# Who makes the low half of the second up-projection weight: GpSimd or VectorE

**Profile.** How to read it: one execution, slowest core, us unless ns; L and a number is a source line. 1 busy time by engine, 2 the same in 40 slices (tenths; PEclk the granted TensorE clock), 3 DMA queues, 4 the chain that set the end, 5 groups by cost and what they waited for, 6 DMA issues and landing times.

```text
span 480.1 us, 7529 instructions
## 1 busy us (share of the span) xinstructions
PE 364.1 (76%) x2293; PEld 295.8 (62%) x2294; DVE 227.5 (47%) x436; ACT 175.7 (37%) x300; POOL 152.0 (32%) x66
## 2 busy tenths in 40 slices
PE   0049087597498489787488999289999899979992
PEld 0046065375375366565477888278888688868882
DVE  0033626557736924935227243063646363654444
ACT  0214414343434433324352322353634453643230
POOL 0025200300210110010002764765638726672042
PEclk9999778599579659659599999799999799989998
DMA  8799400000110010040411233778266837480044
GB/s 126 154 276 381 175 0 2 0 2 0 33 40 0 7 63 12 16 149 5 140 49 42 72 60 23 251 235 274 94 219 202 284 114 253 139 294 25 22 133 146
DMA packets 34709, 54.14 MB, mean 113 GB/s; under 512 B 3770, under 2 KB 27664, under 8 KB 34692
## 3 DMA queue, kind: packets, MB, share of 16 engines
q1 hardware_dynamic: 28508, 44.64, 30.6%
q0 software_dynamic: 3232, 5.50, 4.4%
q10 hardware_dynamic: 2952, 3.79, 2.3%
HBM read 42.41 MB, written 10.34 MB: 110 GB/s over the span
## 4 chain that ended last, share of the span: by engine, by line
PE 43%; DVE 14%; POOL 10%; DMA 10%; ACT 8%; issue 7%; SPq 4%; ACTq 3%; POOLq 0%; DVEq 0%
PE pS L496 21%; PE pV L496 13%; POOL w_parts L448 5%; POOL xs L468 4%; PE pT L496 4%; DMA raw<-in_W 3%; ACT xn L802 3%; DVE pr L1179 3%; DMA row_d<-rows_sb 2%; PE pT L734 2%; DMA bo_b<-in_bo 2%; ACTq L898 2%; SPq L321 2%; POOL yg L486 1%; DMA raw<-in_w1s 1%
## 5 line engine op out<-in xcount | busy, mean ns | idle before, releaser
L448 POOL TENSOR_TENSOR w_parts<-raw,w_parts 128x2048 f32 (+1 forms) x20 | 100.5, 5049 | 54.9 <-ACT w_parts L831 54.9
L496 PE MATMUL pS<-w_parts,xT_hi 128*128 (+1 forms) x352 | 103.9, 419 | 18.2 <-DVE xT_lo L1109 18.2
L496 PEld LDWEIGHTS pS<-w_parts,xT_hi 128*128 128x128 f32 x352 | 67.5, 201 | 32.0 <-issue 19.3
L496 PE MATMUL pV<-w_parts,hT_hi 128*128 (+1 forms) x352 | 67.1, 289 | 1.2 <-DVE hT_lo L1121 1.2
L922 ACT ACTIVATE gl<-pS 128x512 f32<-128x512 f32 x44 | 26.2, 596 | 90.6 <-PE pS L496 90.6
L496 PE MATMUL pS<-w_parts,xT_lo 128*128 (+1 forms) x176 | 57.7, 411 | 0.0
L496 PEld LDWEIGHTS pV<-w_parts,hT_hi 128*128 128x128 f32 x352 | 53.6, 189 | 1.8 <-DVE hT_lo L1121 1.5
L1116 DVE TENSOR_TENSOR hid<-pS,gl 128x512 f32<-128x512 f32 x44 | 30.2, 687 | 46.1 <-ACT gl L922 46.1
L831 ACT ACTIVATE w_parts<-raw 128x2048 f32 (+1 forms) x20 | 38.3, 1913 | 32.9 <-DMA raw<-in_W 24.2
L496 PE MATMUL pV<-w_parts,hT_lo 128*128 (+1 forms) x176 | 49.1, 279 | 0.0
L1121 DVE TENSOR_TENSOR hT_lo<-pT,hT_hi 128x512 fp32r<-128x512 f32 x44 | 30.1, 686 | 30.2 <-ACT hT_hi L1007 28.5
(11 more groups left out here) (167 smaller groups left out, 534.9 us busy)
## 6 DMA issues: line engine op xcount, KB each, us to landing
raw<-in_W SPq DMA_DIRECT2D x24, 1024.0 KB, 5.3
ys<-y_sb SPq DMA_DIRECT2D x20, 128.0 KB, 2.7
xr<-xs SPq DMA_DIRECT2D x19, 128.0 KB, 2.7
raw<-in_w1s SPq DMA_DIRECT2D x2, 1024.0 KB, 7.8
raw<-in_w2s SPq DMA_DIRECT2D x2, 1024.0 KB, 9.6
raw<-in_w3s SPq DMA_DIRECT2D x2, 1024.0 KB, 13.0
xs<-zero POOLq DMA_DIRECT2D x1, 2048.0 KB, 12.9
img<-in_x SPq DMA_DIRECT2D x6, 288.0 KB, 9.6
```

The source lines that it names most:

```text
L448: pool.tensor_tensor(lo, raw[m][:, :], hi.bitcast(F32), ALU.subtract).then_inc(s["w12_lo"], 1)
L496: return pe.matmul(o, l, r, start=start, stop=stop)
```

**Timings so far.**

| | before |
|---|---|
| time, median of 3 runs | 479.18 us (478.69 to 479.96) |
| span of the profiled execution | 480.1 us |
| PE (matmul) busy | 364.1 us, 76% |
| DVE (VectorE) busy | 227.5 us, 47% |
| ACT (ScalarE) busy | 175.7 us, 37% |
| POOL (GpSimd) busy | 152.0 us, 32% |
| POOL, low halves of the up-projections (L448, 20 of them) | 100.5 us busy, 5049 ns mean |
| chain that ended last, by engine | PE 43%, DVE 14%, POOL 10%, DMA 10%, ACT 8%, issue 7% |

**Reference program.**

```python
def geglu(x, w1, w2, w3):
    return jax.nn.gelu(x @ w1, approximate=False) * (x @ w2) @ w3
xf = x.reshape(-1, C)                        # 1104 x 256
shared = geglu(xf, w1s, w2s, w3s)            # 256 -> 1024 -> 256
idx = jnp.argmax(xf @ Wg, axis=-1)           # one of 8 experts
for e in range(N_EXPERTS):
    y = geglu(xf, W1[e], W2[e], W3[e])
    final = final + jnp.where((idx == e)[:, None], y, 0.0)
return (shared + final).reshape(B, T, C)
```

**Patch.** From the first routed expert on, the low half of the second up-projection weight (`w2`) is made by VectorE, at the end of the slot in which ScalarE makes its high half; POOL makes that of the first (`w1`) alone. For the shared expert's first use POOL still makes both. The common semaphore `w12_lo` becomes two, `w1_lo` and `w2_lo`, so each raw buffer's load waits for its own low half.

```diff
             def load_weights(k, m, again=False):
-                if m < 2:
-                    sp.wait_ge(s["w12_lo"], 2 * k - 1 + m)
-                else:
-                    sp.wait_ge(s["w3_lo"], k)
+                sp.wait_ge(s[f"w{m + 1}_lo"], k)
...
             def lower(k, m, slot):
...
-                pool.tensor_tensor(lo, raw[m][:, :], hi.bitcast(F32), ALU.subtract).then_inc(s["w12_lo"], 1)
+                pool.tensor_tensor(lo, raw[m][:, :], hi.bitcast(F32), ALU.subtract).then_inc(s[f"w{m + 1}_lo"], 1)
...
             with pool.Fori(1, AGAIN + 1) as k:
                 lower(k, 0, bass.ds(k % RING, 1))
-                lower(k, 1, bass.ds(k % RING, 1))
...
             def weights_ready(k):
                 pe.wait_ge(s["w12_hi"], 2 * k + 2)
-                pe.wait_ge(s["w12_lo"], 2 * k + 2)
+                pe.wait_ge(s["w1_lo"], k + 1)
+                pe.wait_ge(s["w2_lo"], k + 1)
...
+            def lower2(k):
+                w2 = slice(WCOLS, 2 * WCOLS)
+                if isinstance(k, int):
+                    lo, hi = w_lo[:, k % RING, w2], w_hi[:, k % RING, w2]
+                else:
+                    lo, hi = (w[:, bass.ds(k % RING, 1), w2].rearrange("p a n -> p (a n)") for w in (w_lo, w_hi))
+                dve.wait_ge(s["w12_hi"], 2 * k + 2)
+                dve.tensor_tensor(lo, raw[1][:, :], hi.bitcast(F32), ALU.subtract).then_inc(s["w2_lo"], 1)
...
             slot(2, route)
+            lower2(1)
             with dve.Fori(3, EARLY - 2) as t:
                 slot(t)
             slot(EARLY - 2, lambda: split3(1))
             slot(EARLY - 1)
+            lower2(2)
...
             with dve.Fori(EARLY, nt) as t:
...
                     at["split"] = dve.value_load(tab[0:1, bass.ds(t - EARLY + SPLIT3, 1)], min_val=0, max_val=AGAIN)
+                    at["split12"] = dve.value_load(tab[0:1, bass.ds(t - EARLY + SPLIT12, 1)], min_val=0, max_val=AGAIN)
...
                 slot(t, split_next, look)
+                with dve.If(at["split12"] > 0):
+                    lower2(at["split12"])
```

More of the change, by code:

```diff
@@ L286, in build @@
             "pick_ok count_mm count_ok route rows_ok tab_ok row_st row_in scattered "
-            "w12_hi w12_lo w3_hi w3_lo "
+            "w12_hi w1_lo w2_lo w3_hi w3_lo "
             "xr_in x_tr x_hi x_lo "
```

**Outcome.** The kernel now needs 4.0% more time.

The change makes the kernel slower by 4.05%: 499.80 us (median of 4 runs, 499.39 to 500.62) against 479.57 us (median of 4, 478.69 to 480.85); the ratio is 1.0405, with a 95% interval of 1.0362 to 1.0447. The profiled execution has a span of 498.8 us (480.1 before).

The account below looks back on a forecast made before the run. TensorE was taken to set the pace in the routed stage, save for three load stalls. Lone switches 6.2 us, late ones 3 us, less 1 us from an earlier load, sum to about +8 us: 487 us, within 481 to 491.5.

Parts of the forecast that it names:

- VectorE and POOL exclude each other on these operations: On 128x2048 subtractions the two engines seem to hold each other up: POOL's took 2.2 us longer just behind VectorE's.
- `hT_lo` comes 3.1 us late: At the switch at 339.87: POOL holds until about 346.6, VectorE's subtraction ends at 348.9, hT_lo at 349.6, wanted at 346.50.
- a lone switch costs those 3.1 us and no more: Routed slots: two expert switches that stand alone pay the 3.1 us delay of hT_lo in full, 6.2 us together.
- three switches on slots that run late cost 1 us each: Routed slots: three expert switches fall on slots already late and pay an estimated 1 us each, 3 us.
- two switches followed by a starved stretch absorb the delay: Routed slots: at two expert switches the stall that follows, engines waiting for a weight load, absorbs the delay.
- such a stretch hangs on POOL's first low half: At neighbouring switches the first raw buffer's load waits for this operation (6.75 us), then takes 5.10; three stalls stay.
- the stage ahead of the routed slots gains 1 us: Before the first routed slots, an earlier load of the second raw buffer gives back an estimated 1 us.
- The sum of about +8 us: Whole kernel: 6.2 us and 3 us lost at switches, 1 us given back; 487 us predicted, slower 0.83.
- The strongest rival that was named: Engines don't hold each other up; earlier second load takes some 1.7 us from three stalls; about 476 us; faster 0.1.
- Its 0.4 us for the place of the subtraction alone: Without engines holding each other up, hT_lo comes only 0.4 us late at five switches.

**Why the prediction was right about the wait and too low on what it costs.**

The main cause of the 20 us: at the switches of experts VectorE's new subtraction stands in front of the low half of the hidden tile (`hT_lo`) and waits there until POOL's own low half of the first weight ends. It takes up to 4.58 us in place of 2.29; TensorE then idles for up to 3.4 us, and its granted clock falls to 0.50 for the work behind the longer waits. With the subtraction cut to 64 columns the kernel was 0.7% slower than before, in place of 4.05%; with POOL's operation cut to 64 columns it took 484.22 us in its one run, beside 482.13; with both cut it took 480.90 us beside 482.36, and the two switches that stand alone took 18.78 us each, as before, in place of 23.88 and 25.13.

- That VectorE and POOL exclude each other on these operations: right. VectorE's subtraction started at 349.53 us, POOL's ended at 351.90, and the subtraction ended 2.1 us after that. Cut to 64 columns it still lasted 2.50 us, until POOL was done; with POOL's cut instead it took 2.29 us. The Trainium skill, "SBUF — State Buffer", section "Who interferes with whom", says that a VectorE instruction with two SBUF inputs contends with a GpSimd instruction that reads SBUF, and that whichever comes first keeps the shared ports for its whole length. The trace agrees with both: VectorE's subtraction for the third weight, which started 30 ns ahead of POOL's, kept its 2.29 us while POOL's took 6.75; and the 128x512 products with an input in PSUM kept their 0.68 us while POOL ran.
- That `hT_lo` comes 3.1 us late: right, TensorE waited 3.26 and 3.32 us at the two lone switches (those with two slots until the next).
- That a lone switch costs those 3.1 us and no more, 6.2 us for the two: this is the step that failed. They cost 5.0 and 6.3 us, 11.4 together. The term ended with the wait and left out the work behind it: the down stage (the matmuls with the third weight) ran at a granted clock of 0.50 (1.2 of 2.4 GHz) and took 2.92 us in place of 1.36, and at the second switch the up stage behind it (the matmuls with the first two) 4.21 in place of 2.77. With the subtraction cut to 64 columns the wait was 1.25 us, the clock stayed at 1.00, and the down stage behind it took 1.68 us. The profile before had shown the price of the clock: behind a wait of 2.87 us the same up stage took 5.48 us at a granted clock of 0.50, by this row (stretch and length; busy time of TensorE, its weight loads, VectorE, ScalarE, POOL; granted clock; share of the DMA engines; GB/s):

```profile
374.34:379.82 5.48, 5.48 (x13) 4.21 (x14) 0.99 (x2) 2.67 (x3) 5.48 (x2) 0.50 0.77 240
```

- That three switches on slots that run late cost 1 us each: too low. They cost 3.4, 0.5 and 1.0 us; at the first, a wait of 2.32 us again ended in a slow down stage (2.93 us at a granted clock of 0.50).
- That two switches followed by a starved stretch absorb the delay: right, 0.1 and 0.3 us. In the changed kernel TensorE waits 3.37 and 3.32 us for `hT_lo` there and no longer for the load. That such a stretch hangs on POOL's first low half was not the whole of it: with POOL's operation cut to 64 columns it stayed as long (14.35 us against 14.41), and the weight loads then went out close together, and one took 8.1 us in place of 5.1.
- That the stage ahead of the routed slots gains 1 us: between POOL's first low half and the third expert's, where the load of the second raw buffer starts earlier, 1.7 us were gained, but VectorE's first new subtraction held one of POOL's scatter operations for 2.0 us on the chain (3.10 in place of 1.15 us), which the sum had left out. Another 1.6 us of the profiled difference lie ahead of the scatter and of all that was changed; in the profiles of all kernels the scatter started between 259.5 and 264.4 us, so this need not come from the change.
- The sum of about +8 us became +20.2 us, and 499.8 us lie above the range (481 to 491.5). Of the 18.7 us between the profiled executions, 11.4 lie at the two lone switches (forecast 6.2), 4.9 at the three late ones (3), 0.4 at the two absorbed ones (nothing) and 1.9 ahead of the routed slots (a gain of 1). The strongest rival that was named, engines that don't hold each other up and a time of 476 us, fell with the first point. Its 0.4 us for the place of the subtraction alone was too small as well: with POOL's operation cut to 64 columns TensorE waited 1.03 and 1.08 us, and each lone switch cost 1.3 to 1.4 us.
- With another place in VectorE's order the cost at a switch can vanish: moved one slot later, behind both halves of `hT_lo`, the whole subtraction left one lone switch at 18.78 us. The kernel still took 1.9% more than before, 491.13 us against 482.13; in its profile POOL once started 0.43 us ahead of VectorE's subtraction for the third weight, which then lasted 6.46 us, and that one switch cost 6.9 us; another 4.5 us of that profile lie ahead of the scatter. What moved the runs without a profile is not settled.

**What to carry to other kernels.**

Work moved from an idle engine to a half-idle one is priced by what stands behind it in that engine's order, and by whether its operands let the two engines run side by side: here a VectorE subtraction with two inputs in SBUF, started beside one of POOL, waited until POOL's had ended, even when it had 64 columns to do (2.50 us, against 0.23 without the hold). When such a wait falls on TensorE, look at the granted clock after it: here the stages behind the wait added 1.7 us to a wait of 3.26 at one switch, and 3.0 us to a wait of 3.32 at the other. Note also how narrowly an order is balanced: here VectorE commonly started 30 ns ahead of POOL, and in one profile it started 0.43 us behind it and lost 4.2 us; why is only argued.

**What the runs showed of the hardware.**

- A two-input subtraction on VectorE also seems to hold an indirect DMA operation of POOL: one that started 0.2 us behind it took 3.10 or 3.11 us in place of 1.15, in all five kernels that have the subtraction there, and none took that long in the kernel before.
- The hold goes by start order: VectorE 30 ns ahead made POOL's operation 6.75 us long (4.6 alone), POOL 0.43 us ahead made VectorE's 6.46 (2.29 alone).
- In the changed kernel TensorE's granted clock was 0.50 in the down stage behind waits of 2.32, 3.26, 3.37 and 3.32 us. Behind a fifth, also of 3.32 us, it fell later: 0.83 over the down stage (1.95 us) and 0.67 over the up stage (4.12 us). In the kernel with the subtraction one slot later it stayed at 1.00 behind a wait of 3.06 us, so the length of a wait alone does not tell. Behind ten waits of 1.0 to 1.5 us, in three kernels, it stayed at 1.00, as here (columns as in the row above):

```profile
348.90:350.38 1.48, 0.23 (x4) 0.01 (x1) 1.48 (x3) 0.94 (x2) 0.40 (x1) 1.00 1.02 362
350.38:352.06 1.68, 1.68 (x13) 1.68 (x14) 0.80 (x2) 0.00 (x0) 0.00 (x0) 1.00 1.08 333
```

These two lines are the wait (TensorE is still busy for the first 0.23 us, and then idles 1.25 us) and the down stage behind it, in the kernel with VectorE's subtraction cut to 64 columns. The Trainium skill, "TensorE: Matmul & The Clock Gate", section "Part 1: The HAM clock gate (the "warmup" mystery)", says that the gate passes all pulses or half of them, by how busy the array has been; both levels show in these runs.
